# Layer 0 of a four-layer model: routed attention on the 128 chosen queries only, gathered and put back by products with 0/1 matrices; opening reordered

### What is the reference?

```python
def heavy_attn(xq, ctx, scores_kv, ...):      # 8 heads of 64
    xq, ctx = rmsnorm(xq, rms_g), rmsnorm(ctx, rms_g)
    q = xq @ w_q;  k, v = split(ctx @ w_kv);  v = v * scores_kv
    k, v = concat([null_k, k]), concat([null_v, v])
    return (softmax(q * DH ** -0.5 @ k.T) @ v) @ w_out

def forward(x, ...):
    light = light_attn(x)                     # windowed, 8 heads of 64, all tokens
    sq, iq = route(x, rt_q, NQ=128, ...)      # 50 iterations, then top 128 of 256
    skv, ikv = route(x, rt_kv, NKV=256, ...)  # every token is a key
    routed_out = heavy_attn(x[iq], x[ikv], skv, ...) * sq[..., None]
    out = broadcast_to(null_q, x.shape)
    out = out.at[batch_idx, iq].set(routed_out)
    return light + out

xn = layernorm(x)
x = x + attention(xn) + forward(xn)           # layer 0
```

### Which lines change?

The layer's pipeline has 112 units instead of 128. For each sequence the four heavy units of 256 queries become two of 128 queries and four heads each, with four light units beside them. A rank among the scores gives each chosen token a slot; GpSimd makes two 0/1 matrices for a sequence (`chosen_in`, with the row norm's factor, and `chosen_out`, with the routing weight). A `gather` job multiplies the normalised rows with the first and transposes the second; `heavy_out` makes the 128 output rows; `scatter` multiplies them back into the sequence's 256 rows in the same PSUM sums as the light output. In the opening, the four `fused` products and the transposed `fc` come before the first unit instead of between the first ones, the norms of x's chunks 1 to 3 come after, in steps 0 to 2, and each of the first six jobs has a bank of its own. The routing's iterations begin one step earlier.

```diff
 DESCENT_LAST = DESCENT_FROM + DESCENTS - 1
 ROUTE = Names(scores=DESCENT_LAST, weights=DESCENT_LAST + 1, turn=DESCENT_LAST + 2, columns=DESCENT_LAST + 2,
-              ranks={DESCENT_LAST + 5 + n: (2 * n, 2 * n + 1) for n in range(BATCH)}, choice=DESCENT_LAST + 5 + BATCH)
-
-
-def layer0_jobs():
-
-
-    U = GROUPS * PAIRS
+              ranks={DESCENT_LAST + 3: (0, 1), DESCENT_LAST + 4: (2, 3)} | {DESCENT_LAST + 1 + n: (n,) for n in range(4, TILES)}, choice=DESCENT_LAST + 1 + TILES)
+LIGHT_PAIRS, HEAVY_UNITS = PAIRS // 2, 2
+
+
+def layer0_units():
+
+
+    units = [(g, "main", p) for g in range(SEQS) for p in range(PAIRS)]
+    for g in range(SEQS, GROUPS):
+        light = [(g, "light", p) for p in range(LIGHT_PAIRS)]
+        heavy = [(g, "heavy", m) for m in range(HEAVY_UNITS)]
+        units += light + heavy if g == SEQS else heavy + light
+    return units
+
+
...
+def layer0_jobs(units):
+
+
+    U = len(units)
     before, early, late = [], [[] for _ in range(U + 4)], [[] for _ in range(U + 4)]
-    before += [("x_turn", 0, 0), ("fused", 0, 0), ("fused", 0, 2), ("pair", 0, 0), ("pair", 0, 1), ("values", 0, 0)]
-    for step, jobs in enumerate(([("fused", 0, 1), ("x_turn", 0, 1)], [("fused", 0, 3), ("fold_turn", 0, 0)], [("fold", 0, 0), ("fold", 0, 1)],
-                                 [("bias", 0, 0)], [("x_turn", 0, 2)], [("x_turn", 0, 3)], [("logits", 0, 0)])):
+    before += [("x_turn", 0, 0), ("fused", 0, 0), ("fused", 0, 2), ("fused", 0, 1), ("fused", 0, 3), ("fold_turn", 0, 0), ("pair", 0, 0), ("pair", 0, 1),
+               ("values", 0, 0)]
+    for step, jobs in enumerate(([("fold", 0, 0)], [("fold", 0, 1), ("x_turn", 0, 1)], [("bias", 0, 0), ("x_turn", 0, 2)], [("x_turn", 0, 3)], [("logits", 0, 0)])):
         late[step] += jobs
-    for g in range(GROUPS):
-        ffn = g >= SEQS
-        for p in range(PAIRS):
-            u = PAIRS * g + p
-            if u >= 2:
-                early[u - 2].append(("pair", g, p))
-        if g == 0:
+    for u, (g, kind, i) in enumerate(units):
+        if u < 2:
             continue
-        if not ffn:
-            late[PAIRS * g - 5].append(("values", g, 0))
-            continue
-        for i, job in enumerate((0, 2, 1, 3)):
-            late[PAIRS * g - 5 + i].append(("values", g, job))
-        late[PAIRS * g - 1].append(("null_scores", g, 0))
-        late[PAIRS * (g + 1) + 1].append(("null_probs", g, 0))
+        if kind == "heavy":
+            early[u - 2].append(("heavy_pairs", g, i))
+            late[u - 2].append(("heavy_keys", g, i))
+        else:
+            early[u - 2].append(("pair", g, i))
     for q in range(SEQS):
         late[PAIRS + 4 * q].append(("norm_turn", q, 0))
+    for g in range(1, GROUPS):
+        first = [n for n, unit in enumerate(units) if unit[0] == g][0]
+        if g < SEQS:
+            late[first - 5].append(("values", g, 0))
+            continue
+        first_heavy = units.index((g, "heavy", 0))
+        for i, job in enumerate((0, 2, 1, 3) if first_heavy > first else (1, 3, 0, 2)):
+            late[first - 4 + i].append(("values", g, job))
+        late[first_heavy - 5].append(("gather", g, 0))
+        late[first_heavy - 3].append(("null_scores", g, 0))
+        late[first_heavy + 3].append(("null_probs", g, 0))
+        late[first_heavy + 5].append(("heavy_out", g, 0))
     late[ROUTE.turn].append(("route_turn", 0, 0))
     return before, early, late
 
...
+                        src = w.xlT if is_ffn(g) else k.xnT
                         for half, weights in enumerate(weights_of(g, i)):
                             last = nc.tensor.matmul(jb[:, SEQ * half:SEQ * (half + 1)], weights, src[:, tokens(g)], start=True, stop=True)
+                    elif what == "gather":
+                        q = g - SEQS
+                        pe.wait_ge(s.chosen, 2 * SUB * (q + 1))
+                        for t in range(SUB):
+                            nc.tensor.matmul(jb[:, 0:P], k.xn[:, SUB * q + t, :], w.chosen_in[:, q % 2, t, :], start=(t == 0), stop=(t == SUB - 1))
+                        for t in range(SUB):
+                            last = nc.tensor.transpose(jb[:, P * (t + 1):P * (t + 2)], w.chosen_out[:, q % 2, t, :], k.ident[:, :])
+                    elif what == "heavy_pairs":
+                        wait_saved(pe, ("gather", g, 0))
+                        for n in range(2):
+                            nc.tensor.matmul(jb[:, P * n:P * (n + 1)], w.qkv_h[:, 0, P * (2 * i + n):P * (2 * i + n + 1)], w.xgT[:, g % 2, :], start=True, stop=True)
+                        last = nc.tensor.matmul(jb[:, SEQ:2 * SEQ], w.qkv_h[:, 1, P * 2 * i:P * (2 * i + 1)], w.xrT[:, tokens(g)], start=True, stop=True)
+                    elif what == "heavy_keys":
+                        last = nc.tensor.matmul(jb[:, 0:SEQ], w.qkv_h[:, 1, P * (2 * i + 1):P * (2 * i + 2)], w.xrT[:, tokens(g)], start=True, stop=True)
                     elif what == "values" and is_ffn(g):
...
                         if g == SEQS:
                             pe.wait_ge(s.null_weighted, 2)
-                        for t in range(SUB):
-                            first = tokens(g).start + P * t
-                            last = nc.tensor.matmul(jb[:, PAIRS * t:PAIRS * (t + 1)], w.xrT[:, first:first + P], w.null_w[:, :], start=True, stop=True)
+                        wait_saved(pe, ("gather", g, 0))
+                        last = nc.tensor.matmul(jb[:, 0:PAIRS], w.xgT[:, g % 2, :], w.null_w[:, :], start=True, stop=True)
                     elif what == "route_turn":
...
+                    elif what == "heavy_out":
+                        pe.wait_ge(s.out_saved, units.index((g, "heavy", HEAVY_UNITS - 1)) + 1)
+                        wait_saved(pe, ("null_probs", g, 0))
+                        for n in range(2 * HEAVY_UNITS):
+                            nc.tensor.matmul(jb[:, 0:P], k.outT[:, g % 2, LIGHT_PAIRS + n // 2, P * (n % 2):P * (n % 2 + 1)], w.wo_h[:, n, :], start=(n == 0), stop=False)
+                        last = nc.tensor.matmul(jb[:, 0:P], k.null_probsT[:, 0:P], w.null_out[:, :], start=False, stop=True)
                     elif what == "null_probs":
...
                             rows = slice(HD * j, HD * (j + 1))
                             nc.tensor.matmul(k.psum[score_bank(u, j)][:, :], k.window_rows[rows, :], k.window_cols[rows, :], start=True, stop=False)
                     for t in range(SUB):
+                        p = LIGHT_PAIRS + 2 * i + t if kind == "heavy" else i
+                        at = 0 if kind == "heavy" else P * t
                         for j in range(2):
                             rows = slice(HD * j, HD * (j + 1))
-                            last = nc.tensor.matmul(k.psum[score_bank(u, j)][:, SEQ * t:SEQ * (t + 1)], k.queryT[rows, p, P * t:P * (t + 1)],
+                            last = nc.tensor.matmul(k.psum[score_bank(u, j)][:, SEQ * t:SEQ * (t + 1)], k.queryT[rows, p, at:at + P],
                                                     k.keysT[rows, p, :], start=not masked(u), stop=not masked(u) or t == SUB - 1)
                     last.then_inc(s.scores_ready, 1)
...
                         pe.wait_ge(s.out_saved, u)
-                    for kt in range(SUB):
-                        for j in range(2):
-                            last = nc.tensor.matmul(k.psum[OB][HD * j:HD * (j + 1), 0:SEQ], value(g, 2 * p + j, kt),
-                                                    k.probsT[:, 2 * (u % PAIR_TBUF) + j, kt, :], start=(kt == 0), stop=(kt == SUB - 1))
+                    probsT = k.probsT[:, 2 * (u % PAIR_TBUF):2 * (u % PAIR_TBUF) + 2, :, :]
+                    if kind == "heavy":
+                        for n in range(2):
+                            cols = slice(P * n, P * (n + 1))
+                            for kt in range(SUB):
+                                for j in range(2):
+                                    h = PAIRS + 4 * i + 2 * n + j
+                                    last = nc.tensor.matmul(k.psum[OB][HD * j:HD * (j + 1), cols], value(g, h, kt), probsT[:, j, kt, cols],
+                                                            start=(kt == 0), stop=(kt == SUB - 1))
+                    else:
+                        for kt in range(SUB):
+                            for j in range(2):
+                                last = nc.tensor.matmul(k.psum[OB][HD * j:HD * (j + 1), 0:SEQ], value(g, 2 * i + j, kt), probsT[:, j, kt, :],
+                                                        start=(kt == 0), stop=(kt == SUB - 1))
                     last.then_inc(s.values_weighed, 1)
 
                 def add_to_output(u):
-                    g, p = u // PAIRS, u % PAIRS
-                    ffn = is_ffn(g)
+                    g, kind, i = units[u]
+                    if kind == "heavy":
+                        return
                     pe.wait_ge(s.out_saved, u + 1)
...
+
+                def scatter(g):
```

(110 more changed lines are left out.)

88 lines of the change are left out of this document (42 added, 46 removed).

### Where does the old version spend its time?

One profiled execution on the slowest core, in us unless ns is written; L12 is line 12 of the kernel. 1 busy time (PEld: TensorE's weight loads), 2 busy tenths in 40 slices (PEclk: granted clock), 3 DMA queues, 4 the chain that ended last, 5 costly groups with the idle time before them and its releaser, 6 DMA issues. The chain is left out here.

```text
span 1739.0 us, 31909 instructions
## 1 busy us (share of the span) xinstructions
PE 1565.3 (90%) x10932; PEld 1090.2 (63%) x10932; DVE 1171.2 (67%) x3048; ACT 1003.8 (58%) x2691; POOL 387.4 (22%) x397
## 2 busy tenths in 40 slices
PE   6999999999999999899999895888979957999976
PEld 3677777666666666577877764555547723555543
DVE  4688889887777776456544434677633367999964
ACT  2588888766666666354544442143444437878945
POOL 1211000000000000100321044322443400888820
PEclk7999999999999999899999998799999978999999
DMA  8000000000000000300001022300011131333300
GB/s 264 1 1 2 1 2 2 25 1 2 1 1 2 1 2 1 114 2 1 21 18 32 2 68 83 115 1 2 20 50 56 41 87 21 86 87 90 91 19 25
DMA packets 45563, 62.49 MB, mean 36 GB/s; under 512 B 7624, under 2 KB 32016, under 8 KB 44592
## 3 DMA queue, kind: packets, MB, share of 16 engines
q1 hardware_dynamic: 40864, 51.08, 10.0%
q0 software_dynamic: 4544, 9.38, 1.5%
HBM read 49.88 MB, written 15.75 MB: 38 GB/s over the span
## 5 line engine op out<-in xcount | busy, mean ns | idle before, releaser
L584 ACT ACTIVATE probs<-psum_all,pair_negmax 128x256 f32<-128x256 f32 x512 | 235.9, 473 | 170.5 <-DVE pair_negmax L747 94.2
L2181 POOL TENSOR_TENSOR weighted<-state,c_all 128x512 f32<-128x512 f32 x128 | 163.6, 1298 | 78.6 <-DVE state L2191 64.8
L747 DVE TENSOR_REDUCE pair_negmax<-psum_all 128x2 f32<-128x512 f32 x192 | 123.7, 686 | 67.6 <-PE psum_all L474 67.6
L2191 DVE TENSOR_TENSOR_SCAN state<-decay,psum_all 128x512 f32<-128x512 f32 x128 | 149.0, 1200 | 14.3 <-PE psum_all L2109 11.5
L773 DVE TENSOR_SCALAR probs<-probs,pair_recip 128x256 f32<-128x256 f32 x512 | 146.6, 351 | 4.5
L474 PE MATMUL psum_all<-keys,queryT 64*128 64x256 f32 x1024 | 143.8, 400 | 1.4 <-DVE values L729 0.9
L595 ACT ACTIVATE probsT<-psum_all 128x512 f32<-128x512 f32 x256 | 140.2, 612 | 0.8 <-PE psum_all L485 0.7
L501 PE MATMUL psum_all<-probsT,values 128*64 128x256 f32 x1024 | 138.8, 392 | 0.0
L485 PE MATMUL psum_all<-ident,probs 128*128 128x128 f32 x1024 | 133.8, 274 | 1.8 <-ACT probsT L595 1.8
L485 PEld LDWEIGHTS psum_all<-ident,probs 128*128 128x128 f32 x1024 | 120.3, 141 | 16.3 <-issue 3.6
L474 PEld LDWEIGHTS psum_all<-keys,queryT 64*128 64x128 f32 x1024 | 92.3, 189 | 51.4 <-issue 42.5
(11 more groups left out here) (364 smaller groups left out, 3265.1 us busy)
## 6 DMA issues: line engine op xcount, KB each, us to landing
c_all<-c_rows SPq DMA_DIRECT2D x64, 256.0 KB, 3.3
slots<-slot_fill_dram SPq DMA_DIRECT2D x2, 2535.0 KB, 14.1
ring<-slots SPq DMA_DIRECT2D x18, 260.0 KB, 2.9
keys<-found SPq DMA_DIRECT2D x16, 256.0 KB, 4.4
up<-up_dram SPq DMA_DIRECT2D x1, 2048.0 KB, 7.9
down<-down_dram SPq DMA_DIRECT2D x1, 2048.0 KB, 12.3
up<-up_dram SPq DMA_DIRECT2D x1, 1408.0 KB, 6.0
found<-values,dest POOLq DMA_INDIRECT x78, 2.2
```

The source lines that it names most:

```text
L584: nc.scalar.activation(k.probs[:, 2 * (u % PAIR_BUF) + j, t, :], k.psum[score_bank(u, j)][:, SEQ * t:SEQ * (t + 1)], ACT.Exp, bias=k.pair_ ...
L747: nc.vector.reduce_max(k.pair_negmax[:, u % 2, SUB * j:SUB * (j + 1)], src, AXX, negate=True).then_inc(s.negmax_ready, 1)
L2181: nc.gpsimd.tensor_tensor(w.weighted[:, u % RING, :], w.state[:, u % RING, :], w.c_all[:, u // L3_DC % C_RING, :], ALU.mult)\
L2191: nc.vector.tensor_tensor_scan(w.state[:, u % RING, :], w.decay[:, u % L3_RING, :, :].rearrange("p b n -> p (b n)"), k.psum[u % PARTS_RING ...
```

### What were the times without the change?

| what | value |
|---|---|
| time, median of 3 | 1737.21 us (1735.13 to 1738.3) |
| the profiled execution's own time | 1740.82 us |
| its span | 1739.0 us |
| TensorE matmul busy | 90% of the span |
| VectorE, ScalarE busy | 67%, 58% |
| GpSimd busy | 22% |
| mean granted TensorE clock | 0.96 of full speed |
| 0 to 30 us: TensorE busy, granted clock | 17.24 us, 0.77 |
| 30 to 60 us: TensorE busy, granted clock | 25.54 us, 0.83 |
| 60 to 696 us: granted clock | 1.00 |
| first scores of layer 0 | start at 27.47 us |
| scores of the second and third unit | start at 33.43 and 40.43 us |
| copies of the 128 units' value products | start from 54.1 to 693.5 us |

### Faster or slower?

Change in run time: -2.8%.

The changed kernel takes 1688.91 us (median of 4, 1686.42 to 1693.32) where the kernel before takes 1737.76 us in the same comparison: ratio 0.9722, 95% interval 0.9696 to 0.9748, 49 us faster by the medians. Compared once more, later and on another chip, it took 1685.51 us where the kernel before took 1739.32, ratio 0.9695 (0.9682 to 0.9708).

A forecast was written before the change was run, and what follows sets the result against it. TensorE was taken as the limit where the change acts: 50 us of its work removed, less 28 us of job stalls, plus 4 us in the opening, saves 26 us, likeliest 1710 us, range 1690 to 1728.

The forecast's parts named there:

- forecast 22: Behind unit 64: 50 us of TensorE work removed less 28 us of waits between jobs, 22 us saved.
- sheds 6.2 us of its work: Routed groups: heavy units fall from 21.4 to 14.4 us, 7.0 us a group, 6.2 real after overlap, 50 us in all.
- the value products at half width: Two heavy units of a group: 16 instructions of half width, 1.1 to 2.2 us a unit, say 3.2 for both.
- the projections: Two heavy units of a group after the change: projections cost TensorE 3.5 us.
- 3 to 4 us of stall a group, some 28 us in all: Routed groups: ten late jobs in six steps share one bank; five a group directly follow another job and wait for its copy.
- A ScalarE copy was priced at 1.14 us: Job bank: a job made at 510.26 is out of the bank at 511.40 when ScalarE copies it.
- the forecast's own prices for the five: Five directly following jobs a group: ScalarE copy 510.26 to 511.40, VectorE copy 0.4 to 0.9 us by its width.
- forecast 4: Opening: fused products start earlier and leave the first steps, which took 6 to 7 us where later ones take 5; 4 us saved.
- The strongest way to be slower: Routed heavy units: doubled value-product cost plus a chain from gather to heavy output, 3.5 us more a group, about 1742 us; slower: 0.06.

### Why was the prediction right in direction and short by half?

The kernel became 49 us faster (1737.8 to 1688.9 us, ratio 0.9722), and 26 us were forecast; the time lies 1 us below the forecast range of 1690 to 1728 us. The change did three things in three stretches, and the runs of each alone took 33, 11 and 7 us off, where 22, 4 and nothing were forecast.

1. **The routed attention on 128 queries: 33 us, forecast 22.** This is the main cause. Alone it took the kernel from 1738.8 to 1705.9 us. The forecast said that TensorE is the limit behind unit 64 and that a group of one sequence sheds 6.2 us of its work; measured are 6.4 us: busy 41.8 us a group before (167.26 us in 4 groups) and 35.4 after (141.74). It hit, in part by two errors that cancel: the value products at half width cost 1.10 us a heavy unit and not 1.6, the projections 4.0 us a group and not 3.5.

   The step that failed is the next: "3 to 4 us of stall a group, some 28 us in all" from jobs that follow each other in one PSUM bank. The mechanism is right, the size is not. TensorE's idle time rose from 0.7 to 2.9 us a group, so 2.2 us more and not 3.5, 18 us in all and not 28. A ScalarE copy was priced at 1.14 us from the end of the job's products, read off one copy; 0.42 us of that passed before the copy began, with ScalarE still busy with other copies, and 0.72 us was the copy. In the changed kernel the longest wait was for the same kind of copy, which began 0.04 us after the products' end and took 0.69 us, and TensorE stood 0.78 us for it. The other four waits were for smaller copies (0.25 to 0.42 us each, of 128 or 256 columns; one began 0.25 us late) and were 0.56, 0.52, 0.52 and 0.37 us. Three of the five copies are ScalarE's; the forecast's own prices for the five would have come to 4.2 to 5.2 us, still further off than the 3 to 4 it took.

   So a group went from 42.5 to 38.3 us, 4.15 us less, 33 us for eight. Giving the jobs a third place in a step, so that fewer follow each other directly, with the same 989 matrix instructions in four groups, took the idle time to 0.7 us a group and the kernel from 1685.5 to 1672.0 us; that shows the waits for what they were.

2. **The opening: 11 us, forecast 4.** The new opening in the kernel before took it from 1738.8 to 1727.4 us, and unit 8 came 11.0 us earlier. The forecast named the right things (fused products earlier and out of the first steps) and gave them a round number, with no chain behind it. What held the old opening is a chain through ScalarE and VectorE: in the trace before, the first projection waits 4.90 us for ScalarE's copy of `fused`, the table load of 1.28 us lies right in front of that copy, and ahead of the load ScalarE waits 2.61 us for VectorE, which does the norms of all chunks first. Fused products in front with the norms left there made the kernel 0.16% slower, since VectorE then waited 7.5 us for a square root behind the copies (up to 3.5 us of it because the products in front of the copies ran at half clock in that run); moving the norms alone made it 0.15% faster, since the copies still stood behind the square roots and the table load. Only both together gave the 11 us. How much of that is TensorE's clock is not fully shown. Filler products in the old order raised the granted clock of the first 30 us from 0.77 to 0.94 and moved unit 8 by 0.1 us, but the first projection still ran at half clock there (3.54 us; 1.99 in the new opening). Two runs with the same new opening, one with 6.8 us more of half clock in the first 60 us, differ by 2.2 us over units 0 to 8. So the chain is the larger part, and a few us may be the clock that the new order keeps.

3. **ScalarE's order: 7 us, forecast nothing.** The diff moves ScalarE's copies of a step's jobs ahead of the routing's iteration in that step. The prediction did not mention it. Before, a copy that TensorE waited for stood behind an exponential and a logarithm which themselves wait for VectorE: 0.81 us on TensorE, 8 times, 6.5 us in all. This order alone took the kernel from 1738.8 to 1731.5 us (0.9951), and putting the old one back in the changed kernel cost it 6.9 us in the same stretch.

By the medians the three parts alone sum to 52 us, and the whole has 49 us in one comparison and 54 us in another (by the ratios 55, 48 and 53). The first trace of the whole, of the slowest of its four executions, has three spells of half clock behind unit 64, and there it takes 299.8 us; the second has none and takes 294.9 us. Those 4.9 us are of the size of the difference between the two comparisons. Why spells come in some executions is open.

The strongest way to be slower, value products at twice their cost and TensorE held up at every heavy unit, did not happen: the half-width products cost what the full-width ones do, and no wait of TensorE in the steady groups ends at the maxima or exponentials. (Its time of 1742 us does not follow from its terms either: 3.5 us more for each of 8 groups, over 1711 us, is 1739. The 1711 are the 1737.2 us of before less the forecast 26.)

### What carries over to other kernels?

Where one engine is the limit, its removed busy time can be summed from rows to a few per cent; the wait for a shared buffer should be priced for each pair by the length of its own copy (here 0.25 to 0.69 us) and by whether the copying engine will be free at that moment, not by one copy that itself stood in a queue; and it should be counted only where nothing lies between the two jobs. Read every hunk of a diff, also a moved loop of three lines: an in-order engine that serves two chains should first do what the limiting engine waits for, and then what waits for others. If two engines wait for each other in turn, price both moves together, for each alone may give nothing. A run with fillers tells about the clock only for the instructions that had the full clock in it: look at those that others wait for.

### What did the hardware show unexpectedly?

- Products with 128 moving columns and 64-wide output, two at a time in the two halves of the array: 16 of them took 1.10 us, 8 with 256 columns 1.08 us. The time went by columns, and twice the weight loads cost 2%. (An instruction of 256 columns on the full array took 0.28 us, one of these 0.135 us.)
- Raising the clock bought nothing where copies set the pace: in the old opening 10 us less at half clock in the first 60 us brought unit 8 0.1 us earlier. In the new one, 6.8 us more at half clock went with 2.2 us more for units 0 to 8.
- The granted clock fell to 0.5 (1.2 GHz) for 3.4 us now and then in a stretch with TensorE busy 92% of the time, three times in one trace of a program and not once in another trace of the same program, and each spell cost 1.6 us (a group with one took 39.95 us and not 38.33). Ahead of the first spell TensorE had been busy 17.93 of 20 us, with no gap over 0.8 us; in the other trace it was busy 17.93 us of the same 20 us of work, and no spell followed. The Trainium skill, page "TensorE: Matmul & The Clock Gate", section "What's actually happening", says that the gate goes by how busy the engine has recently been. The traces agree only loosely: with the same program and the same idle time the spells came or stayed away.
- A free half of another bank is no second place for jobs: the Trainium skill, page "PSUM — Partial Sum Buffer", section "PSUM bank collisions raise a hardware error", says that two engines must not touch one bank in the same partitions at once. No run here shows it; the third place in a step was used instead.
